# Two item tables built inside the blocks that use them, with destinations loaded as bytes

## The diff under test

The function that built a table in its own block is split into a part for each engine, called at the start of that engine's program in the edge-sum block. GpSimd waits for the source items only (`t_src`), SyncE in layer 1 for the places only (`t_places`), TensorE for the weights or sources and for VectorE's last reading of the banks. The table's scratch space moves from SCR to XTRA, and the hand-written load of ScalarE's Copy table is gone. Destinations come as the low byte of each index (compared with the low byte of the item's node). The reset of counters between the layers moves to VectorE's start in the projecting stage; semaphores of the phases before are cleared by GpSimd at the end of that stage, and its own in the clearing block of the second edge sum. In the final addition, one semaphore for each group of tiles counts the loads of both halves, and VectorE waits for both before it adds the first.

```diff
-        def build_table(block, weights):
+        def table_vector(dve, weights):
...
+            if not weights:
+                st(nc.vector.tensor_copy(node_low, node_items[:]))
                 st.wait()
+                st(nc.vector.tensor_scalar(node_low, node_low, 255, None, ALU.bitwise_and))
                 st.wait()
+                st(nc.vector.tensor_copy(node_items[:], node_low))
...
+            st(nc.vector.tensor_tensor(by_item(key_items[:]), by_tile(6), by_item(outside), ALU.add))
+            for t, by in ((ends, -CHUNK), (starts, -CHUNK), (base, WIN * CHUNK)):
+                st(nc.vector.tensor_scalar(t[:], t[:], float(by), None, ALU.add))
+            st.wait()
+            dve.sem_inc(t_read, 1)
+
+        def table_scalar(act, weights):
+            act.wait_ge(t_sum, 1)
+            nc.scalar.activation(by_item(src_items[:]), by_tile(2), ACT.Copy).then_inc(t_src, 1)
+            if weights:
+                act.wait_ge(t_sum, 3)
+                nc.scalar.activation(by_item(w_items[:]), by_tile(4), ACT.Copy).then_inc(t_w, 1)
+                act.wait_ge(t_w, 1)
+
+        def table_tensor(pe, weights):
...
             @block.gpsimd
             def _(pool):
-
+                pool.wait_ge(t_src, 1)
                 for n in range(TPG * CHUNK):
...
             @block.tensor
             def _(pe):
+                table_tensor(pe, weights=True)
+                pe.wait_ge(t_w, 1)
+                pe.wait_ge(t_read, 1)
...
         with nc.Fori(0, n_chunks) as chunk:
-            with nc.Block() as block:
-                build_table(block, weights=True)
             with nc.Block() as block:
                 edge_sum0(block, chunk)
...
+        earlier = list(of_phase)
+        of_phase.clear()
...
                 every_tile(pool, (gather, 6), (beyond, 4))
+                for s in earlier:
+                    pool.sem_clear(s)
...
             @block.vector
             def _(dve):
+                st = Steps(dve, c_again)
+                upper = SCR[0:GROUPS, 5120:5120 + GE]
+                st(nc.vector.tensor_scalar(upper, e_mod, float(WIN), float(WIN), ALU.is_ge, ALU.mult))
+                st.wait()
+                st(nc.vector.tensor_tensor(e_mod, e_mod, upper, ALU.subtract))
+                first_chunk(st)
...
         with nc.Block() as block:
             project(block)
-
-        end_phase()
...
-        f_dst = XTRA[0:WIN, 0:UN * GE].bitcast(i32).rearrange("p (k n) -> p k n", n=GE)
+        f_dst = XTRA[0:WIN, 0:UN * GE // 4].bitcast(u8).rearrange("p (k n) -> p k n", n=GE)
...
-                    sp.dma_start(f_dst[:, slot, :], io["dst_row"][ds(group * GE, GE)].partition_broadcast(WIN)).then_inc(f_in[slot], 16)
+                    sp.dma_start(f_dst[:, slot, :], io["dst_low"][ds(group * GE, GE)].partition_broadcast(WIN)).then_inc(f_in[slot], 16)
                     sp.dma_start(f_rhs[0:WIN, slot, :], QD[ds(node, WIN), :]).then_inc(f_in[slot], 16)
+                sp.wait_ge(t_places, 1)
                 walk_items(sp, load_places, (load, 0))
...
-        with nc.Block() as block:
-            @block.vector
-            def _(dve):
-                st = Steps(dve, c_again)
-                upper = SCR[0:GROUPS, 0:GE]
...
         with nc.Fori(0, n_chunks1) as chunk:
             with nc.Block() as block:
-                build_table(block, weights=False)
-            with nc.Block() as block:
                 edge_sum1(block, chunk)
             with nc.Block() as block:
-                clear(block, table_sems + f_sems)
+                clear(block, table_sems + f_sems + projected)
...
             for g in range(NG):
                 tiles = range(g * GRP, (g + 1) * GRP)
+                dve.wait_ge(j_in[g], 64 if g == NG - 1 else 32)
                 for a, (keep, done) in enumerate(((keep1, j_half), (keep2, j_x))):
-                    dve.wait_ge(j_in[a][g], 32 if g == NG - 1 else 16)
...
-        "dst_row": dst,
+        "dst_low": np.ascontiguousarray(dst).view(np.uint8)[::4],
```

More of the change, by code:

```diff
@@ L12 @@
 from concourse import mybir
-f32, i32, u32 = mybir.dt.float32, mybir.dt.int32, mybir.dt.uint32
+f32, i32, u32, u8 = mybir.dt.float32, mybir.dt.int32, mybir.dt.uint32, mybir.dt.uint8
 ALU, ACT, AX = mybir.AluOpType, mybir.ActivationFunctionType, mybir.AxisListType
@@ L327, in build @@
         end_phase()
[L330 to L337, removed]
+        t_in, t_rows, t_base, t_wide, t_sum, t_st, t_src, t_w, t_places, t_read = (
+            sem("t_" + n) for n in ("in_group", "rows", "base", "base_wide", "sums", "st", "sources", "weights", "places", "read"))
+        table_sems = [t_in, t_rows, t_base, t_wide, t_sum, t_st, t_src, t_w, t_places, t_read]
+        scratch = lambda k, width=CHUNK: XTRA[:, 512 + k * CHUNK:512 + k * CHUNK + width]
+        rel, outside = scratch(0, TPG * CHUNK), scratch(TPG, TPG * CHUNK)
+        in_group, past_end = scratch(8)[0:GROUPS, :], scratch(9)[0:GROUPS, :]
+        base_f, above_i = scratch(10)[0:1, :], scratch(11)[0:1, :].bitcast(i32)
+        base_wide, in_block = scratch(12), scratch(13)
+        in_block_i = scratch(9).bitcast(i32)
         by_item = lambda row: row.rearrange("p (j t) -> p j t", t=TPG)
@@ L343, in load_chunks @@
                                   skip_runtime_bounds_check_because="counted up to MAXCHUNKS")
[L345 to L348, removed]
-        def build_table(block, weights):
-            size = P if weights else WIN
-            @block.vector
-            def _(dve):
-                st = Steps(dve, t_st)
-                st(nc.vector.tensor_scalar(past_end, iota[0:GROUPS, 0:CHUNK], ends[:, 0:1], None, ALU.is_ge))
-                st.wait()
[L359 to L363, removed]
+        part_i, part_f = XTRA[:, 2046:2047].bitcast(i32), XTRA[:, 2047:2048]
@@ new lines, in build @@
+        node_low = scratch(TPG)[0:WIN, :].bitcast(i32)
+        def table_vector(dve, weights):
+            size = P if weights else WIN
+            st = Steps(dve, t_st)
+            st(nc.vector.tensor_scalar(past_end, iota[0:GROUPS, 0:CHUNK], ends[:, 0:1], None, ALU.is_ge))
+            st.wait()
+            nc.vector.scalar_tensor_tensor(in_group, iota[0:GROUPS, 0:CHUNK], starts[:, 0:1], past_end,
+                                           ALU.is_ge, ALU.subtract).then_inc(t_in, 1)
+            dve.wait_ge(t_rows, 1)
+            st(nc.vector.scalar_tensor_tensor(base_f, iota[0:1, 0:CHUNK], float(WIN), BANKS[1][0:1, 0:CHUNK], ALU.mult, ALU.add))
+            st(nc.vector.tensor_copy(group_of[:], BANKS[0][0:1, 0:CHUNK]))
+            st.wait()
+            st(nc.vector.tensor_scalar(base_f, base_f, float(NODES), None, ALU.min))
+            st.wait()
+            dve.sem_inc(t_base, 1)
+            st(nc.vector.tensor_copy(base_of[:], base_f))
+            st(nc.vector.tensor_scalar(above_i, base_f, float(WIN), None, ALU.add))
+            st.wait()
+            dve.sem_inc(t_places, 1)
+            st(nc.vector.tensor_scalar(blk_of[:, 0::2], above_i, size.bit_length() - 1, None, ALU.arith_shift_right))
+            st(nc.vector.tensor_scalar(blk_of[:, 1::2], base_of[:], size.bit_length() - 1, None, ALU.arith_shift_right))
+            dve.wait_ge(t_wide, 1)
+            st(nc.vector.tensor_copy(base_wide, BANKS[5][:, 0:CHUNK]))
+            st(nc.vector.tensor_scalar(node_items[:], BANKS[5][0:WIN, 0:CHUNK], part[0:WIN, 0:1], None, ALU.add))
+            st.wait()
+            if not weights:
+                st(nc.vector.tensor_copy(node_low, node_items[:]))
+                st.wait()
+                st(nc.vector.tensor_scalar(node_low, node_low, 255, None, ALU.bitwise_and))
@@ L364, in _ @@
                 st.wait()
-                st(nc.vector.tensor_scalar(base_f, base_f, float(NODES), None, ALU.min))
+                st(nc.vector.tensor_copy(node_items[:], node_low))
+                st(nc.vector.tensor_copy(in_block_i, base_wide))
+                st(nc.vector.tensor_copy(part_i, part[:]))
                 st.wait()
-                dve.sem_inc(t_base, 1)
-                st(nc.vector.tensor_copy(base_of[:], base_f))
-                st(nc.vector.tensor_scalar(above_i, base_f, float(WIN), None, ALU.add))
+                st(nc.vector.tensor_scalar(in_block_i, in_block_i, WIN - 1, None, ALU.bitwise_and))
@@ L370, in _ @@
+                st(nc.vector.tensor_scalar(part_i, part_i, WIN - 1, None, ALU.bitwise_and))
                 st.wait()
[L371 to L374, removed]
@@ L375, in _ @@
-                dve.wait_ge(t_wide, 1)
-                st(nc.vector.tensor_copy(base_wide, BANKS[5][:, 0:CHUNK]))
-                nc.vector.tensor_scalar(node_items[:], BANKS[5][0:WIN, 0:CHUNK], part[0:WIN, 0:1], None, ALU.add)
-                st.wait()
[L379 to L424, removed]
@@ new lines, in table_vector @@
+                st(nc.vector.tensor_copy(in_block, in_block_i))
+                st(nc.vector.tensor_copy(part_f, part_i))
+                st.wait()
```

(66 more changed lines are left out.)

## The program it belongs to

```python
edge_index = jnp.stack([src, dst])
x = x + _L0_gnn_ref(_layernorm(x), L0_gnn_weight, src, dst, edge_weight)
#   relu(segment_sum(edge_vals[:, None] * (h @ weight)[edge_src], edge_dst))
x = x + _L0_ffn_ref(_layernorm(x)[None], ...)[0]     # top-1 of 8 experts, capacity 1.25
x = x + _L1_gnn_ref(_layernorm(x), edge_index, edge_attr_64, ...)
#   m = relu(concat([h[src], h[dst], edge_attr]) @ eW1 + eb1) @ eW2 + eb2
#   agg = segment_sum(m, dst); layer_norm(h + mlp(concat([h, agg])))
x = x + _L1_ffn_ref(_layernorm(x)[None], ...)[0]     # top-2 of 8 experts
```

## The kernel as it stood

| | |
|---|---|
| median of 3 runs | 2230.24 us (2227.31 to 2234.09) |
| profiled execution | 2225.28 us, its span 2223.2 us |
| busy | PE 1917.8 (86%), DVE 1088.0 (49%), ACT 674.4 (30%), POOL 1097.5 (49%) |
| gathers of the first edge sum (L474) | 416, mean 985 ns, each 0.30 us after the one before |
| sums of the first edge sum (L520) | 832 records, 490.2 us |
| destination loads of the second edge sum (L1137) | 104, 128 KB each |
| HBM | 267.23 MB read, 76.74 MB written |

### Profiler output for the unedited kernel

One profiled execution on the slowest core, in us unless ns is written; L12 is line 12 of the kernel. 1 busy time (PEld: TensorE's weight loads), 2 busy tenths in 40 slices (PEclk: granted clock), 3 DMA queues, 4 the chain that ended last, 5 costly groups with the idle time before them and its releaser, 6 DMA issues. The chain is left out here.

```text
span 2223.2 us, 28618 instructions
## 1 busy us (share of the span) xinstructions
PE 1917.8 (86%) x5862; PEld 968.7 (44%) x5863; DVE 1088.0 (49%) x2308; ACT 674.4 (30%) x1153; POOL 1097.5 (49%) x1158
## 2 busy tenths in 40 slices
PE   1889999999764999798799999999978998499992
PEld 1333333333452666543333333333335555366672
DVE  6223332232360000196588888888863665434445
ACT  1333333333441222132233333333332212122220
POOL 1777777777523000152576666666631456612221
PEclk9965555555776999899799999999989999699996
DMA  4333333333434666187799999999967663122225
GB/s 133 102 101 102 101 102 101 101 101 102 144 111 162 252 255 243 69 287 278 210 265 262 260 261 263 260 262 266 265 190 194 152 153 84 39 65 65 63 60 187
DMA packets 185755, 371.03 MB, mean 167 GB/s; under 512 B 38603, under 2 KB 89631, under 8 KB 185303
## 3 DMA queue, kind: packets, MB, share of 16 engines
q0 software_dynamic: 63488, 188.31, 29.9%
q1 hardware_dynamic: 121848, 181.35, 27.4%
q10 hardware_dynamic: 351, 0.64, 0.1%
HBM read 267.23 MB, written 76.74 MB: 155 GB/s over the span
## 5 line engine op out<-in xcount | busy, mean ns | idle before, releaser
L520 PE MATMUL banks<-SCR 128*128 128x257 f32 x832 | 490.2, 696 | 51.7 <-ACT SCR L485 37.9
L1119 POOL DMA_INDIRECT SCR<-src_proj,src_items x416 | 396.7, 954 | 216.2 <-DVE SCR L1177 91.9
L474 POOL DMA_INDIRECT SCR<-h_rows,src_items x416 | 409.6, 985 | 172.9 <-ACT SCR L485 76.4
L1200 PE MATMUL banks<-SCR 128*128 128x512 f32 x832 | 387.2, 608 | 15.6 <-DVE SCR L1164 14.0
L520 PEld LDWEIGHTS banks<-SCR 128*128 128x128 f32 x832 | 202.6, 303 | 339.2 <-ACT SCR L485 339.2
L1149 ACT ACTIVATE SCR<-SCR 128x1024 f32<-128x1024 f32 x208 | 219.9, 1057 | 364.9 <-DVE SCR L1177 364.9
L485 ACT ACTIVATE SCR<-SCR,w_items 128x256 f32<-128x256 f32 x416 | 211.6, 509 | 329.0 <-DMA SCR<-h_rows,src_items 326.8
L510 DVE TENSOR_TENSOR BIG<-BIG,banks 64x257 f32 x208 | 87.6, 421 | 363.3 <-PE banks L520 360.1
L1177 DVE TENSOR_TENSOR SCR<-SCR,banks 128x1024 f32<-128x1024 f32 x208 | 253.6, 1219 | 16.1 <-DMA SCR<-src_proj,src_items 6.8
L1200 PEld LDWEIGHTS banks<-SCR 128*128 128x128 f32 x832 | 150.4, 191 | 250.2 <-issue 178.4
L1211 PE MATMUL banks<-SCR,zeros 128*64 128x512 f32 x832 | 201.4, 605 | 0.0
(11 more groups left out here) (281 smaller groups left out, 2053.8 us busy)
## 6 DMA issues: line engine op xcount, KB each, us to landing
expert_in<-zeros SPq DMA_DIRECT2D x61, 512.0 KB, 11.1
BIG<-in_L_ffn_w SPq DMA_DIRECT2D x16, 1024.0 KB, 8.6
SCR<-in_attr_t SPq DMA_DIRECT2D x104, 128.0 KB, 4.2
XTRA<-in_dst_row SPq DMA_DIRECT2D x104, 128.0 KB, 4.7
SCR<-dst_proj SPq DMA_DIRECT2D x104, 128.0 KB, 5.6
BIG<-zeros SPq DMA_DIRECT2D x25, 512.0 KB, 4.1
XTRA<-BIG SPq DMA_DIRECT2D x92, 128.0 KB, 4.8
BIG<-in_L_ffn_W SPq DMA_DIRECT2D x16, 512.0 KB, 6.0
```

The costliest lines, as they stand in the source:

```text
L474: nc.gpsimd.indirect_dma_start(out=rows0[:, n % R0, :], out_offset=None, in_=H0, in_offset=bass.IndirectOffsetOnAxis(ap=src_items[:, n:n + ...
L520: mm = nc.tensor.matmul(BANKS[slot][:, 0:257], S0[:, slot, t * P:(t + 1) * P], msg0[:, (slot * TPG + t) % NMSG, :], start=t == 0, stop=t = ...
L1119: nc.gpsimd.indirect_dma_start(out=f_rows[:, n % R1, :], out_offset=None, in_=PROJ, in_offset=bass.IndirectOffsetOnAxis(ap=src_items[:, n: ...
L1200: mm = nc.tensor.matmul(BANKS[t], f_cat[:, slot, t * P:(t + 1) * P], f_rhs[:, slot, :], start=True, stop=True)
```

## Timing with the edit

New time over old: 0.9893, so faster.

| | before | after |
|---|---|---|
| median | 2230.88 us (2227.31 to 2234.09, 4 runs) | 2207.07 us (2205.97 to 2207.43, 4 runs) |
| ratio | | 0.9893, 95% interval 0.9876 to 0.991 |
| profiled execution, its span | 2225.28 us, 2223.2 us | 2205.97 us, 2204.3 us |

The kernel became faster by 23.8 us, 20.1 to 27.7 us by the interval.

A forecast was written before the change was run, and what follows sets the result against it. It took GpSimd's gathers to pace the first edge sum and TensorE the second, so earlier starts end them earlier. Terms: 6.5 + 13.7 - 2 = 18.2 us less, giving 2212 us, range 2205 to 2220.

The forecast's parts named there:

- First table: Ahead of the first edge sum: first gather leaves at about 47.7 us instead of 54.51, 6.8 us earlier, 6.5 counted.
- Second table: Ahead of the second edge sum: from table start to first product about 12 us instead of 21.9, so 9.9 us gained.
- The bytes: Destination loads of the second edge sum: 96 KB less for each of 104 items, counted as 0 since TensorE sets the pace.
- Blocks around the second table: Before the second table: block at 1050.60 us moves into the stage before, 2.3 us; one clearing block goes, estimated 1.5 us.
- feared slow comparison of bytes: VectorE, second sum: comparing bytes takes twice its half microsecond, 0.2 us per item, 21 us, about 2233 us; slower chance 0.03.
- Final addition: At the kernel's end: halves waited for together, so the last 2.06 us of first halves move behind the wait, plus 2 us.

## Afterwards

### Why the forecast held, and which of its terms were mis-sized

The forecast was 2212 us, range 2205 to 2220, as a sum of 18.2 us less; measured were 2207.07 us and 23.8 us less. The main cause is the one forecast: the gathers and loads of both edge sums start while the table is still being built. With the blocks joined but those starts held until the table's end, the kernel took 2220.73 us, so 13.7 of the 23.8 us are the overlap (11.8 us by the ratios to the kernel before, 0.9946 against 0.9893; 14.5 us by the start of the next stage in the traces). With the tables in blocks of their own and all else changed it took 2223.93 us, so about 3.2 us more belong to the two block boundaries. With these 16.9 us, and the 5.2 us that the kernel took longer (2212.23 us) when the clearing block and the counters' block were put back, 22.0 of the 23.8 us are accounted for by leaving parts of the change out. (In the series of these experiments the kernel before took 2232.16 us, 1.3 us more than in the first one.)

First table. The forecast had the first gather go from 54.51 to about 47.7 us and the first sum end 6.5 us earlier, because GpSimd's gathers set its pace. The gather left at 47.45 us and the sum ended 6.3 us earlier. The gathers kept their pace: 535.0 us from the first to the last of the 416 before, 535.2 after, which is 1.29 us for one and not the 1.25 of the forecast. The Trainium skill's "Trainium Architecture — The Big Picture", section "What this means for kernel authors", says that the engines are independent processors, and that a matmul on TensorE does not hold up a copy on VectorE unless a semaphore stands between them; the trace agrees, with gathers from 47.45 us under a table that VectorE finished at 53.6.

Second table. The forecast gave about 12 us from the table's start to the first product, instead of 21.9; it took 11.9 us, 10.0 us less. Before, VectorE's first comparison had waited 10.87 us for a load; now it comes right behind the table. The sum behind it keeps its pace of 5.50 us for an item, so all of it stayed. A further 1.9 us came between the first product and the second item's (5.9 us instead of 7.8), which the forecast didn't have. The bytes alone brought 0.8 us of that. With the change complete but the tables in blocks of their own it was 6.6 us, so joining the blocks, with the early loads, brought another 0.7; the remaining 0.4 is not isolated.

Blocks around the second table: this term was too small. The forecast took 2.3 us for the block of the counters and an estimated 1.5 us for the clearing block, for which it named no row, 3.8 us together. With both put back, the way from the last store to the table grew from 3.07 to 8.97 us, which is 5.9 us. What was mis-sized is the clearing itself: the kernel before cleared 50 semaphores in that gap, from 1046.7 to 1050.2 us, so 3.5 us where the forecast had 1.5. In the changed kernel 35 clears stand at the end of the projecting stage, from 1022.5 to 1025.1 us, where GpSimd does them while TensorE is still at work, until 1038.7 us. The clears of the projecting stage's own semaphores did not vanish but moved behind the second sum: 42 clears there instead of 19, and the way to the next stage grew from 3.3 to 4.8 us. The forecast left that out. Net 4.4 us.

The bytes (32 KB of destinations for an item instead of 128): counted as 0, since TensorE sets the pace of the second sum. The cycle stayed at 5.50 us while the DMA share fell from 1.02 to 0.84. Alone the bytes gave a timed 3.8 us (1.6 to 5.8), of which the trace places 1.0 us at the first items, so this term was a little too small. The feared slow comparison of bytes is not there: its median is 486 ns with bytes and 487 ns with 32-bit integers. The Trainium skill's "DMA: Bandwidth & Descriptors", section "Specifications", gives 512 bytes as the smallest transfer for full rate; the rows of bytes have just 512 bytes each. No run here has smaller ones, and the landing times don't test it: the destinations landed in 3.6 us instead of 4.7, but the attributes, 128 KB for an item before and after, also landed in 3.4 us instead of 4.2.

Final addition: this term was wrong. The forecast let the last 2.06 us of first halves move behind the last load and added 2 us. The additions did move: counted from the first load of this stage, the last output transfer was issued at 29.2 us instead of 27.4, which is 6.2 us before the end of the span instead of 8.1. But from the first load of this stage to the end it took 35.4 us after (2168.91 to 2204.3) and 35.5 before (2187.73 to 2223.2); in the other runs 35.4 with separate waits and 35.3, 35.7 and 35.9 with the joint one. What ends last seems to be a DMA engine that was behind already. From 2217.2 to 2222.2 us before, and from 2200.3 to 2203.3 us after, the DMA share is 0.07 at 24 GB/s, about the work of one of the 16 DMA engines (one is 0.06), and no other engine is busy. After the change the share was as low (0.08) from 2196.3 to 2198.3 too, before the last large outputs got going. So one DMA engine seems to work off earlier transfers while the others wait for the additions, and the 2 us that the additions lost fall into its time. That is read from the traces; no kernel was built to test it.

The sum by the traces up to the stage behind the second edge sum: 6.3 (first sum) - 1.9 (the stages between the sums) + 5.9 (blocks around the second table) + 10.0 (its first product) + 1.9 (the second item) - 1.5 (clears behind the second sum) = 20.7 us; the timelines show 20.8. That lies inside the interval of 20.1 to 27.7. The 1.9 us gained at the second item and the 1.9 us lost between the sums are both missing from the forecast and cancel out; that they do is luck.

The 1.9 us lost between the sums go with the change. From the end of the first sum to the last store of the projecting stage it took 448.2 us before and 448.1 with the bytes alone, but 449.8 to 450.3 in all four kernels that have the rest of the change. 0.2 us of it are three more semaphores to clear behind the first sum (14 instead of 11). About 0.9 us falls where the clock rose later: in the stage behind the first sum, which began at 597.1 us before and at 591.0 after, the kernel before was granted 1.00 from 602 to 607 us, and the changed one 0.83 in the stretch that answers to it, 596 to 601 us (0.77 to 0.86 in the other three, 1.00 with the bytes alone), where 0.5 and 1.00 are TensorE's two levels, 1.2 and 2.4 GHz. In the 5 us ahead TensorE had been busy for 4.0 us in both, at 0.53 and at 0.50. The first of VectorE's additions in that stage came 6.1 us earlier than before, the last one 5.2 us. Why the clock rose later, and where the rest went, stays open.

Behind the second sum nothing but the final addition was changed, and yet the rest took 568.7 us before, 570.6 after, 570.2 with the tables in their own blocks, 574.0 with the loads held, 573.0 with the clearing and counters' blocks put back and 575.4 with the bytes alone. The difference of 3 us between 20.8 and the medians' 23.8 is of the size of this scatter and has no located cause.

### What to carry to other kernels

Where a small preparation stands in a block of its own ahead of a long pipelined stage, look at which of its results the slowest engine of that stage needs first, and let it wait for that alone; start the loads of the stage's first items during the preparation as well. The whole wait that goes is gained if the engine that sets the pace has no slack. Price a phase boundary with the semaphores it clears, and ask where moved clears reappear. A load made smaller is worth only what the engine that sets the pace was waiting for it, even when the DMA share reads 1.02.

### What the runs showed of the hardware that I had not expected

A DMA share of 1.02 over 100 us did not bind: with 0.84 the cycle of an item was the same 5.50 us. Clearing semaphores on GpSimd costs 70 to 76 ns each from one to the next (35 in 2.6 us, 50 in 3.5 us), though each record lasts only 38 ns. Joining a block saved 0.2 us at one table and 3.0 us at the other, so a boundary had no fixed price here: it cost what the joined engines could do in its place. And all six traces close with 3 to 5 us at a DMA share of 0.07 and 24 GB/s, so the end seems to be set by one DMA engine of 16, and 2 us of later work on VectorE did not show in it.
